# Casting weights in small DRAM pieces, keeping the first four tiles where they land, waits by chunk, and swapped keys by matmuls of 64 columns

## The diff under test

1. `wall` is laid out as 4 pieces of 128x512 per tile and x and y as 128x512 pieces per chunk, so that a DMA reads or writes runs of 512 values (2 KB of float32, 1 KB of bf16) where it had runs of 1024 or 16384.
2. The first four tiles are cast by GpSimd's DMA straight into the four `wbuf` (`direct`), and SyncE writes them from there to `wtmp` (`keep`) for the later blocks. The casts through DRAM are 24; they are issued 6 after the squares of x, 4 after scaling, then one every second step up to step 26.
3. The four swapped tiles are gone. In odd blocks each of the keys' matmuls of 128 columns becomes two of 64 columns, each with the other head's weights.
4. K of chunk 0, R, F and G wait for their input chunk by chunk. `key_sq` moves from the end to the head of GpSimd's step. In the prologue VectorE takes T ahead of centring.

```diff
-NW = 32
+NW = 28
@@ build_program
-    x_h = nc.dram_tensor("x", [BSEQ, NJ, 128, CH * 512], F32, kind="ExternalInput").ap()
-    w_h = nc.dram_tensor("wall", [NW, 128, 2048], F32, kind="ExternalInput").ap()
+    x_h = nc.dram_tensor("x", [BSEQ, NJ, CH, 128, 512], F32, kind="ExternalInput").ap()
+    w_h = nc.dram_tensor("wall", [NW, 4, 128, 512], F32, kind="ExternalInput").ap()
@@ sync
+        def keep(i):
+
+            e.wait_ge(d_dir[i], 16)
+            w = w_index(LOADS[i])
+            e.dma_start(out=wtmp_h[w], in_=wbuf[i][:]).then_inc(d_cast[w], 16)
+
         def load(i):
             n, sl = LOADS[i], i % NSLOT
             w = w_index(n)
-            if w not in [w_index(m) for m in LOADS[:i]]:
+            if w not in [w_index(m) for m in LOADS[NSLOT:i]]:
                 e.wait_ge(d_cast[w], 16)
-            if i >= NSLOT:
-                e.wait_ge(p_d, LAST_OF[i - NSLOT] + 1)
+            if i < 2 * NSLOT:
+                e.wait_ge(d_cast[w_index(LOADS[i - NSLOT])], 16)
+            e.wait_ge(p_d, LAST_OF[i - NSLOT] + 1)
+            if i >= 2 * NSLOT:
                 e.wait_ge(d_w[sl], w_val(i - NSLOT))
@@ sync
-        for i in range(NSLOT + 2):
-            load(i)
+        for i in range(NSLOT):
+            keep(i)
+        load(NSLOT)
+        load(NSLOT + 1)
@@ gpsimd
-            e.dma_start(out=wtmp_h[w], in_=w_h[w]).then_inc(d_cast[w], 16)
+            e.dma_start(out=wtmp_h[w].rearrange("p (q f) -> p q f", q=4), in_=w_h[w].rearrange("q p f -> p q f")).then_inc(d_cast[w], 16)
...
-            e.dma_start(out=rt[:][:, 1024 * i:1024 * i + 1024], in_=x_h[b // NJ, b % NJ][:, 1024 * i:1024 * i + 1024],
+            e.dma_start(out=rt3[:, 2 * i:2 * i + 2, :], in_=x_h[b // NJ, b % NJ, 2 * i:2 * i + 2].rearrange("c p t -> p c t"),
                         accum_op=OP.add).then_inc(d_res[i], 16)
...
+        def direct(i):
+
+            e.dma_start(out=wbuf[i][:].rearrange("p (q f) -> p q f", q=4),
+                        in_=w_h[w_index(LOADS[i])].rearrange("q p f -> p q f")).then_inc(d_dir[i], 16)
+
         x_load(0)
-        for k in range(3):
-            cast(k)
+        for i in range(NSLOT):
+            direct(i)
@@ tensor, dense
-                if k in "KQV" and x % 2 == 0:
-                    e.wait_ge(s_scl, 8 * (b + 1))
-                if k == "R" and x == 0:
-                    e.wait_ge(v_mix, 16 * (b + 1))
-                if k == "G" and x == 0:
-                    e.wait_ge(g_ka, 8 * (b + 1))
@@ tensor, dense, for each m of a group
+                if k == "K" and x == 0 and (b > 0 or f):
+                    e.wait_ge(s_scl, 8 * b + (m + 1 if b > 0 else CH))
+                if k == "R" and x == 0:
+                    e.wait_ge(v_mix, 16 * b + 2 * m + 1)
+                if k == "F" and x == 0:
+                    e.wait_ge(v_mix, 16 * b + 2 * m + 2)
+                if k == "G" and x == 0:
+                    e.wait_ge(g_ka, 8 * b + m + 1)
...
-                    mm = e.matmul(out, w3[:, m, 128 * (x % 2):128 * (x % 2) + 128], rhs, start=f, stop=l)
+                    o = 128 * (x % 2)
+                    if k == "K" and b % 2:
+                        for r in (0, 64):
+                            mm = e.matmul(out[r:r + 64, :], w3[:, m, o + 64 - r:o + 128 - r], rhs, start=f, stop=l)
+                    else:
+                        mm = e.matmul(out, w3[:, m, o:o + 128], rhs, start=f, stop=l)
```

More of the change, by code:

```diff
@@ L142, in w_index @@
     k, b, x = DENSE[n]
-    return (28 if k == "K" and b % 2 else 4 * "KQVRFGO".index(k)) + x // 2
+    return 4 * "KQVRFGO".index(k) + x // 2
 def w_val(i):
-    return 16 * (i // NSLOT + 1)
+    return 16 * (i // NSLOT)
 CASTS = [w_index(LOADS[i]) for i in range(len(LOADS))]
@@ L311, in build_program @@
     d_cast = [sem(f"d_cast{i}") for i in range(NW)]
+    d_dir = [sem(f"d_dir{i}") for i in range(NSLOT)]
     d_w = [sem(f"d_w{i}") for i in range(NSLOT)]
@@ L474, in y_store @@
             e.wait_ge(v_d, V_D[NUM[("O", b, 2 * i + 1)]])
-            e.dma_start(out=y_h[b // NJ, b % NJ][:, 1024 * i:1024 * i + 1024], in_=rt[:][:, 1024 * i:1024 * i + 1024]
+            e.dma_start(out=y_h[b // NJ, b % NJ, 2 * i:2 * i + 2].rearrange("c p t -> p c t"), in_=rt3[:, 2 * i:2 * i + 2, :]
                         ).then_inc(d_y[i], 16)
@@ L498, in gpsimd @@
             x_sq(0, c)
-        for k in range(3, 8):
+        for k in range(NSLOT, 10):
             cast(k)
@@ L504, in gpsimd @@
             scale(e, 0, c)
-        for k in range(8, 12):
+        for k in range(10, 14):
             cast(k)
@@ L511, in gpsimd @@
             b, st = g // 64, g % 64
+            for m in range(8):
+                if b < NBLK and after("F", b, m, 1) == g:
+                    key_sq(b, m)
             for S in REC_AT[g]:
@@ L536, in gpsimd @@
                     res(b, i)
-            for m in range(8):
-                if b < NBLK and after("F", b, m, 1) == g:
-                    key_sq(b, m)
-            for k in range(12, NW):
-                if g == 2 * (k - 12):
+            for k in range(14, NW):
+                if g == 2 * (k - 14):
                     cast(k)
@@ L581, in dense @@
                 if half == 0 and x % 2 == 0:
[L582 removed]
+                    if i < NSLOT:
+                        e.wait_ge(d_dir[i], 16)
+                    else:
+                        e.wait_ge(d_w[i % NSLOT], w_val(i))
             if half == 0:
[L584 to L589 removed]
                 if k == "O" and x == 0:
@@ L811, in vector @@
         dense(0)
+        dense(1)
         for c in range(5):
             centre(e, 0, c)
-        dense(1)
         for c in range(5):
@@ L916, in _rot_rows @@
     return w.reshape(H, DH, C)[:, idx, :].reshape(C, C)
-def _turned(w):
-    return w.reshape(H // 2, 2, DH, C)[:, ::-1].reshape(C, C)
 def _by_load(w):
-    return w.T.reshape(CH, 128, 4, 256).transpose(2, 1, 0, 3).reshape(4, 128, 2048)
+    return w.T.reshape(4, 2, 128, 4, 256).transpose(3, 0, 2, 1, 4).reshape(4, 4, 128, 512)
 def _host_inputs(inputs):
@@ L940, in _host_inputs @@
         _by_load(_rot_rows(wkqv[0:C])), _by_load(_rot_rows(wkqv[C:2 * C])), _by_load(wkqv[2 * C:3 * C]),
-        _by_load(wr), _by_load(wk), _by_load(wv), _by_load(wo),
-        _by_load(_turned(_rot_rows(wkqv[0:C])))], axis=0))
+        _by_load(wr), _by_load(wk), _by_load(wv), _by_load(wo)],
+        axis=0))
     mu2 = np.ascontiguousarray(np.concatenate(
@@ L959, in _host_inputs @@
         xc = np.ascontiguousarray(
-            xb.reshape(BSEQ, NJ, 512, CH, 128).transpose(0, 1, 4, 3, 2)
-        ).reshape(BSEQ, NJ, 128, CH * 512)
+            xb.reshape(BSEQ, NJ, 512, CH, 128).transpose(0, 1, 3, 4, 2))
         in_maps.append({"x": xc, "wall": wall, "mu2": mu2, "ropemaps": maps})
@@ L971 @@
     for c in range(NCORES):
-        y = np.asarray(res.results[c]["y"]).reshape(BSEQ, NJ, 128, CH, 512)
-        outs.append(y.transpose(0, 1, 4, 3, 2).reshape(BSEQ, T, C))
+        y = np.asarray(res.results[c]["y"]).reshape(BSEQ, NJ, CH, 128, 512)
+        outs.append(y.transpose(0, 1, 4, 2, 3).reshape(BSEQ, T, C))
     return np.ascontiguousarray(np.concatenate(outs, axis=0), dtype=np.float32)
```

6 lines of the change are left out of this document (3 added, 3 removed).

## What the kernel has to compute

```
xn = layernorm(x)                                 # no scale or bias, over 1024 channels
K, Q, V = split(xn @ W_kqv.T); Q, K = rope(Q), rope(K)
attn = softmax(causal(Q K^T / 8)) V               # 16 heads of 64, 2048 tokens
xprev = xn moved by one token, zero at the first
xr = mu_r*xn + (1-mu_r)*xprev;  xk = mu_k*xn + (1-mu_k)*xprev
y = x + attn @ W_o.T + sigmoid(xr @ W_r.T) * (square(relu(xk @ W_k.T)) @ W_v.T)
```

## Baseline

| what | value |
|---|---|
| time, median of 3 runs | 1874.83 us (1872.19 to 1876.01) |
| the profiled execution: its time | 1865.81 us |
| its span (core 5, the slowest) | 1863.9 us (the cores: 1836.9 to 1863.9) |
| TensorE (PE) busy | 1375.8 us, 74% |
| VectorE (DVE) busy | 1097.6 us, 59% |
| ScalarE (ACT) busy | 798.4 us, 43% |
| GpSimd (POOL) busy | 611.8 us, 33% |
| chain that ended last | PE 31%, SyncE's queue 24%, DMA 15%, DVE 13%, issue 12% |

### One profiled run, no edit

The page is one execution under the profiler, slowest core; times in us unless marked ns, Lnnn a source line. Parts: engine busy times, 40 slices in busy tenths (PEclk is TensorE's granted clock), DMA queues, the critical chain, the costliest instruction groups (busy, mean ns, idle before and its releaser), DMA issues.

```text
span 1863.9 us, 30557 instructions; the slowest of 8 cores (1836.9 to 1863.9 us)
## 1 busy us (share of the span) xinstructions
PE 1375.8 (74%) x8832; PEld 649.3 (35%) x8832; DVE 1097.6 (59%) x1609; ACT 798.4 (43%) x1504; POOL 611.8 (33%) x647
## 2 busy tenths in 40 slices
PE   1375659798778877677877898798877877866665
PEld 0132224334433333333333444344433333333322
DVE  3152128547755686666886348557755677766763
ACT  0022222364436544466544342354436534566641
POOL 7113462345234421232412473345234421200100
PEclk7687779999989998899889999899989998988877
DMA  9899998999999999999998977999999999998994
GB/s 126 144 134 168 146 151 190 202 230 201 209 216 216 178 202 192 197 227 184 179 178 182 219 145 175 211 240 193 208 224 214 176 198 192 218 190 162 176 166 110
DMA packets 676928, 348.10 MB, mean 187 GB/s; under 512 B 618896, under 2 KB 633248, under 8 KB 676256
## 3 DMA queue, kind: packets, MB, share of 16 engines
q1 hardware_dynamic: 657792, 295.81, 80.3%
q0 software_dynamic: 18976, 50.35, 17.7%
HBM read 188.75 MB, written 33.55 MB: 119 GB/s over the span
## 4 chain that ended last, share of the span: by engine, by line
PE 31%; SPq 24%; DMA 15%; DVE 13%; issue 12%; ACT 4%; POOL 1%; DVEq 0%; ACTq 0%; POOLq 0%
PE ps L610 21%; SPq L382 14%; DMA pt<-pbuf 5%; DMA rr<-rb 4%; PE ps L663 4%; SPq L364 4%; DVE nm L775 3%; DMA swp<-swp 3%; DVE nm L780 3%; PE ps L686 3%; DMA wbuf<-wtmp 3%; SPq L389 2%; SPq L346 2%; DVE ps L785 1%; ACT pbuf L860 1%
## 5 line engine op out<-in xcount | busy, mean ns | idle before, releaser
L856 ACT ACTIVATE pbuf<-ps,nm 128x128 bf16<-128x128 f32 (+11 forms) x384 | 366.1, 954 | 703.4 <-DVE nm L775 650.9
L775 DVE TENSOR_REDUCE nm<-ps 128x1 f32<-128x128 f32 (+11 forms) x384 | 389.5, 1018 | 267.7 <-PE ps L668 221.3
L663 PE MATMUL ps<-ktil,qdup 64*128 64x512 bf16 (+3 forms) x1280 | 261.2, 368 | 165.9 <-ACT pbuf L860 110.5
L610 PE MATMUL ps<-xn,wbuf 128*128 128x512 bf16 x1024 | 270.8, 411 | 117.7 <-DVE ktil L741 55.3
L482 POOL CAST rb<-rec 128x256 bf16<-128x256 f32 x128 | 62.2, 486 | 851.8 <-DVE rec L799 851.7
L610 PE MATMUL ps<-xr,wbuf 128*128 128x512 bf16 x1024 | 275.1, 417 | 41.7 <-POOL xr L466 15.2
L686 PE MATMUL ps<-pt,vtok 128*64 128x256 bf16 (+1 forms) x2304 | 180.3, 286 | 85.9 <-DMA pt<-pbuf 71.3
L860 ACT ACTIVATE pbuf<-ps,nm 128x1024 bf16<-128x1024 f32 x128 | 142.6, 1114 | 228.8 <-DVE ps L785 205.1
L663 PEld LDWEIGHTS ps<-ktil,qdup 64*128 64x128 bf16 x1280 | 67.3, 94 | 394.2 <-issue 391.6
L780 DVE TENSOR_REDUCE nm<-ps 128x1 f32<-128x1024 f32 x128 | 156.1, 1220 | 56.5 <-PE ps L663 56.2
L610 PEld LDWEIGHTS ps<-xn,wbuf 128*128 128x128 bf16 x1024 | 96.0, 103 | 244.2 <-issue 156.9
(11 more groups left out here) (59 smaller groups left out, 1551.9 us busy)
## 6 DMA issues: line engine op xcount, KB each, us to landing
wbuf<-wtmp SPq DMA_DIRECT2D x224, 512.0 KB, 4.7
wtmp<-wall POOLq DMA_DIRECT2D x32, 512.0 KB, 17.3
swp<-swp SPq DMA_DIRECT2D x128, 128.0 KB, 3.5
y<-rt POOLq DMA_DIRECT2D x32, 512.0 KB, 6.1
xn<-x POOLq DMA_DIRECT2D x32, 256.0 KB, 9.6
pt<-pbuf SPq DMA_TRANSPOSE x512, 4.8
rt<-x POOLq DMA_DIRECT2D x32, 256.0 KB, 6.8
qdup<-qdup SPq DMA_DIRECT2D x48, 128.0 KB, 4.1
```

Of the source, the lines that this page charges most:

```text
L610: mm = e.matmul(out, w3[:, m, 128 * (x % 2):128 * (x % 2) + 128], rhs, start=f, stop=l)
L663: mm = e.matmul(ps[:, co:co + N], qd4[r:r + 64, h // 2, chn % 2, 128 * t:128 * t + 128], kt4[r:r + 64, h // 2, chn, 0:N], start=True, stop ...
L775: e.tensor_reduce(out=nm[:, u:u + 1], in_=ps[:, co:co + kext], axis=AX.X, op=OP.max, negate=True).then_inc(v_max, 1)
L856: e.activation(P[:, 0:kext], ps[:, co:co + kext], AF.Exp, bias=nm[:, u:u + 1], scale=1.0, accum_out=l0[:, u:u + 1]).then_inc(a_exp, 1)
```

## On the chip

Run time went down by 2.7%.

The changed kernel takes 1821.55 us, median of 4 runs (1815.54 to 1831.98), against 1873.51 (1866.58 to 1876.01) for the kernel before beside it: a ratio of 0.9734 [0.968, 0.9788]. The medians are 52 us apart and the ratio gives 2.7%; the prediction had 76 us, 4.0%. Some executions of these kernels show a lower clock on the cores of one die and are some per cent longer: every ratio here is taken without them, a run's median over all its executions. The profiled executions are 1865.81 and 1831.98 us, 34 us apart: before's is shorter than all four of its timed runs, this one is the longest of its four. So a profile can show where time went, and the size is taken from the medians.

The account below looks back on a forecast made before the run. It took the kernel to lose time in the prologue and block 0, where SyncE's transfers wait behind long cast runs. Terms -72 - 6 + 2 + 0 = -76 us gave a median of 1799 us, 4.0% faster, range 1762 to 1842.

Parts of the forecast that it names:

- Block 0 ends at 254, -72 us: End of block 0: 254 us instead of 326 at 186 GB/s, -72 us including the prologue's 30; ends -13 and -105.
- latency behind long runs first, lack of throughput second: Prologue and block 0: SyncE's transfers wait behind 64 KB cast runs of 4.5 us; lack of DMA throughput matters less.
- Rival A: Casts bound by throughput: block 0 stays at 151 GB/s, ends at 313, sum -17 us, 1858 us; chance 0.11.
- First scores at 60: Prologue: with four tiles cast direct, first scores at 60 us instead of 90, -30 us.
- A piece at 98 to 136 ns: DMA queues: a 1 KB cast packet costs 98 to 136 ns of an engine, as the input's do.
- Rival C: Cast pieces written to DRAM are dear: slower from 170 ns each, 1906 us at 200 ns; chance 0.05.
- Transposes landing after 4 to 6 us: Block 0: with casts in pieces, SyncE's transposes land after some 4 to 6 us, as a sign of the forecast.
- Waits by chunk, -6: All blocks: chunk waits and `key_sq` first cut TensorE's 15.2 us wait for F's squares, -6 us; ends 0 and 15.
- Swapped keys, +2: Odd blocks: 256 key matmuls become 512 of 64 columns running in overlapping pairs, +2 us; ends 0 and +68.
- Rival B: Odd blocks: halves of the swapped keys don't overlap, +68 us instead of +2, 1865 us; chance 0.04.
- x and y, 0: Input, residual and output in shorter runs: same bytes, 0 us; 5 us slower is in the range.
- Blocks 1 to 7 within 2 us each: Blocks after block 0: each as long as before the change, within 2 us, as a sign of the forecast.

Follow-up runs that it names:

- e2: The changed kernel with the weights' DRAM layout and the casts' 64 KB runs of before, direct tiles kept; 1846.75 us, 0.9868 of the kernel before.
- e1: The changed kernel with 16 casts through DRAM left out, so later groups use wrong weights; 1774.5 us in the profiled execution, median 1789.78.
- e10: The changed kernel with 18 casts reading float32 from SBUF instead of DRAM and the maps loaded once, results wrong; 1793.7 us, 0.9565 of the kernel before.
- e7: The kernel before with only the layout of `wall` and the casts in runs of 512 values, 32 casts kept; 1838.75 us, 0.9841.
- r9: The changed kernel itself measured again as a reference on another chip; 1825.17 us, 0.9731 of the kernel before.
- e12: The kernel before with only x and y in DRAM pieces of 512 values; 1860.81 us, 0.9905.
- e5: The changed kernel with the waits of before and `key_sq` back at the end of GpSimd's step; 1826.75 us, 0.9784 of the kernel before.
- e6: The changed kernel with odd blocks' keys as unswapped matmuls of 128 columns, scores partly wrong; 1820.46 us, 0.974 of the kernel before.
- e3: The changed kernel with x and y in DRAM as before, in runs of 1024 values; 1841.4 us, 0.9835 of the kernel before.
- e11: The changed kernel with all casts kept but issued nearer their use, one every second step to 39; 1815.01 us, 0.9677 of the kernel before.

## Afterwards

### Why the prediction was right or wrong

The direction and the range held; the size was short by a third. The largest term was at least twice what came, and one that was put at 0 paid about 18 us. That the time lies well inside the range is in part luck: without x and y it would stand near 1839 us, just under the range's end of 1842.

- **Block 0 ends at 254, -72 us: this term was mis-sized, and it is the step that failed.** The profiled core ended block 0 at 289, -37; the mean core at 286.4 instead of 314.6, -28. The bytes were right (47.2 forecast, 47.14 moved), the rate was not: I took 186 GB/s, that of block 0 after its last cast, and it is 163 up to that end and 160 in block 0. That rate belongs to a stretch without casts, and the change doesn't remove the casts, it only cuts them up. The row that should have been nearest was block 0's own 158 GB/s. Behind the number stood the reading "latency behind long runs first, lack of throughput second"; e2 shows it for the prologue, but in block 0 the time goes with the number of casts left for it (e1, e2) and with the DRAM that they read (e10), and pieces gave nothing where they were issued as densely as in the change (6 us in e7). "Block 0 over 220 us long" was named as a sign of being wrong, and it came: 226 on the profiled core, 222.6 in the mean. Rival A was right about the casts there, but its end at 313 us didn't come either, as it held the prologue to the old rate, where 169 GB/s stand for 133. The 290 us with which the range ended is what came.
- **First scores at 60.** 63.0 on the profiled core, near by two misses that partly cancel. Keys and queries took 9.3 us and not 12.3, so the swap was issued at 46.8, sooner than worked out. From there to the sum it took 11.8 us and not 4.9: that price was read at 81 us of the earlier trace rows, and here the swap runs beside more casts. I gave the credit to the direct tiles. e7 and e2 show that it is the pieces': pieces without direct tiles 70.6, direct tiles with long runs 94.2.
- **A piece at 98 to 136 ns.** 128, 127 in r9. Rival C, dear from 170 ns, is refuted; a tile costs 512 x 128 ns = 65 us of an engine where it cost 72 (68 us with the 133 ns of the 1 KB pieces alone). The Trainium skill, DMA: Bandwidth & Descriptors, section Why small descriptors are slow (HBM only), gives every descriptor a fixed cost. No loss by it shows at these sizes: e7 and e12 cut the same bytes into more packets and are faster, 0.9841 and 0.9905.
- **Transposes landing after 4 to 6 us.** 14.0, where it was 8.5 before the change. Behind it is most likely that the casts issued before the first scores had an idle prologue of 91 us to run in, and now run beside the steps; e1, with 4.6 us, fits that.
- **Waits by chunk, -6.** The stall went, 15.2 us to 2.1. What it gave in time is open: 9 us by e5's ratio with intervals that take in 0, nothing by the means (1811.2 and 1811.9). The forecast, 6 with ends of 0 and 15, is neither shown nor refuted.
- **Swapped keys, +2.** The halves overlap: 1.94 us for 16 of them, 1.92 for 8 whole, 32 x 0.02 = 0.6 us for all groups by this pair of rows. Rival B, +68 us, is refuted by that and by e6's 0.974.
- **x and y, 0.** Measured -0.95% (e12), 18 us, and about as much by e3, 19; by the means over the cores 7 and 16. The term was put at 0 with at most 5 us allowed, because the bytes are the same, so this step failed too, to the change's gain: it brought the sum from some 35 us to 52. Its cause is open.
- **Blocks 1 to 7 within 2 us each.** They aren't: blocks 1, 2, 4 and 5 moved by +3.0, -6.3, -2.9 and +4.5 in the mean, and in the change's second profiled execution by 0.0, -6.1, -2.4 and +2.2. So block 2 and block 4 are shorter in both; by which wait is not shown.

The means over the cores differ by 36 us, the medians by 52. Of the 16 between them I can only say that before's profiled execution is 8 us under its median and the change's 10 over its own.

### What to carry to other kernels

Before crediting shorter runs with a stretch, ask what is left of the work. In block 0 the casts in pieces moved waits about and gave 0.8 us in the change and 6 in e7; fewer casts (e1), casts that don't read DRAM (e10) and casts issued over the whole stretch (e11) gave 57, 33 and 8. The share of busy DMA engines did not tell this: it was 0.92 in block 0, and 1.12 in a block without casts. Where one small transfer stands alone behind long runs, as the swap in the prologue, the cut is worth tens of us. A stall that is seen in the list of waits is not yet a term of the sum: of the 13 us that this change took off one, e5 can't tell whether any came back in time.

### What the runs showed of the hardware that I had not expected

- SyncE's 128 KB swap took 42.6 us to land in the prologue behind 64 KB runs of GpSimd's queue and its own queue's stores and loads (e2), and 9.4 us in the same place beside pieces of 128 ns (the change).
- A cast piece of 2 KB in and 1 KB out costs 127 to 128 ns from DRAM and 106 ns from SBUF, with eight cores casting; sparing the reads, and the maps' later loads with them, raised the core's rate from 167 to 191 GB/s.
- GpSimd issues a DMA of 512 rows in 0.75 us (four in 3.01) or 0.72 (six in 4.34); from the input's and the 16-row cast's issue I had estimated 0.99.
- Reading and writing x and y in runs of 512 values instead of 1024 made the kernel 0.95% [0.71, 1.19] faster (e12).
- The DMA share of a block can pass 1 where two queues are busy: 1.12 at 198 GB/s in block 1, 0.96 at 160 in block 0 with its casts.
